# Attention and pooled multi-head attention on one core: keys, values, scores and pooling laid out anew

## The edit

Layer 0 keeps its arithmetic. f and g's weights and the folded weights are padded to 128 columns and rows; all four images' first projections and scores are issued early, in banks of their own; keep_g is on VectorE for all four. In layer 1:

- Keys and values: the pooled map is written into `xz`, twice, with e (the head's parity) choosing which pixels are kept beside zeros; one matmul of 256 columns and one of 128 give keys with rows on partitions, and the values. A stream transpose (`turn_kv`) turns the keys, and POOL adds the bias into `k_heads`.
- The values get their bias on VectorE (`bias_v`), are stored to a DRAM buffer `v_d`, and two DMAs load them from there into their rows of `v_heads`, in pieces of 64 bytes. SyncE does this for all images ahead of the results' stores.
- Scores: eight matmuls for an image, each of 32 rows and 128 columns, into four banks (`bk_s`), j choosing rows and bank. Units u hold two of the banks. The transposes go to the upper half of the same banks.
- Pooling: image 0 on VectorE, images 1 to 3 on POOL.
- attend_1 writes each product three times (102 columns in place of 34).
- The order on every engine is written out anew.

```diff
+            sp.wait_ge(v_ones, E)
+            for b in range(B):
+                sp.wait_ge(vb_kept, b + 1)
+                sp.dma_start(v_d[b], v_rows[:, b, :]).then_inc(v_out, 16)
+                sp.wait_ge(v_out, 16 * (b + 1))
+                for e in range(E):
+                    sp.dma_start(v_heads[e * M:(e + 1) * M, b, :, :, e, 0:D].rearrange("m j s d -> m (j s) d"),
+                                 v_d[b].rearrange("(h e p) (g d) -> e (p g) h d", e=E, p=PP, d=D)[0]).then_inc(v_in, 16)
...
+            def pool_1(b):
+                pool.wait_ge(y_kept, b + 1)
...
+                step(po.tensor_tensor(rows_sum[:, b], y_rows[:, :, 0, :], y_rows[:, :, 1, :], ALU.add))
+                step(po.tensor_tensor(rows_sum[:, b], rows_sum[:, b], y_next[:, :, 1, :], ALU.add))
...
+                step(po.tensor_tensor(sums, cols[:, :, :, 0], cols[:, :, :, 1], ALU.add))
+                step(po.tensor_tensor(sums[:, :, 0:PW - 1], sums[:, :, 0:PW - 1], cols[:, :, 1:PW, 0], ALU.add))
+                mean_to_xz(po, b, 0).then_inc(pooled_pool, 1)
+                mean_to_xz(po, b, 1).then_inc(pooled_pool, 1)
...
-                for gk in range(G):
-                    last = mm(out[:, :, gk, :], l_("wkv")[:, gk * KV:(gk + 1) * KV], xp[:, b, :], start=True, stop=True)
...
+                mm(bk_z[:, 0:4 * C].rearrange("n (v e c) -> n v e c", v=2, e=E)[:, :, 0, :], xz[:, b, 0, :], l_("wkv"),
+                   start=True, stop=True)
+                mm(bk_z[:, C:2 * C], xz[:, b, 1, :], l_("wkv")[:, 0:C], start=True, stop=True).then_inc(kv_ps, 1)
...
-                mm(bk_s1[s][:, :], q_heads[:, b, s].rearrange("c i p -> c (i p)"),
-                   k_heads[:, b, s].rearrange("c e j m -> c (e j m)"), start=True, stop=True).then_inc(s1_ps, 1)
...
+                for s in range(HALF):
+                    for j in range(J):
+                        rows = slice(j * Q, (j + 1) * Q)
+                        last = mm(s_bank(j)[:, s * P:(s + 1) * P], q_heads[rows, b, s, :],
+                                  k_heads[rows, b, s, :], start=True, stop=True)
+                        if s == HALF - 1 and j % 2 == 1:
+                            last.then_inc(s1_ps, 1)
...
+            def attend_1(b, u):
+                if b == 0 and u == 0:
+                    pe.wait_ge(v_ones, E)
+                pe.wait_ge(v_in, 16 * E * (b + 1))
+                pe.wait_ge(pt1_kept, U * b + u + 1)
+                for j in range(2):
+                    for s in range(HALF):
+                        last = mm(o_ps_unit[u][:, j * HALF + s].rearrange("n r e v -> n r (e v)"), pt1[:, b, u, j, s, :],
+                                  v_heads[:, b, 2 * u + j, s].rearrange("m e v -> m (e v)").unsqueeze(1)
+                                  .to_broadcast([P, THRICE, E * VW]), start=True, stop=True)
...
+            def turn_kv(b):
...
+                v.transpose(k_raw[:, b].rearrange("c x k p -> c x (k p)"),
+                            bk_z[:, 0:2 * C].rearrange("n (e x d) -> n x e d", e=E, d=D)).then_inc(kv_turned, 1)
+
+            def bias_v(b):
+                dve.wait_ge(kv_ps, b + 1)
+                v.tensor_tensor(v_rows[:, b, :], bk_z[:, 2 * C:3 * C], l_("bv"), ALU.add).then_inc(vb_kept, 1)
```

More of the change, by code:

```diff
@@ L225, in _ @@
[L225 to L233, removed]
@@ L411, in conv_1_last @@
+            def conv_1_last(u):
+                pe.wait_ge(o_turned, LAST + u + 1)
+                mm(res_bank_last[u][:, 0:P], l_("wo1"), o_cols[:, LAST, u * P:(u + 1) * P], start=True,
                    stop=True).then_inc(res_ps, 1)
-            def fill(times):
-                pe.wait_ge(warm_clear, 1)
-                for _ in range(times):
-                    mm(bk_k[:, 0:P], warm[:], warm[:], start=True, stop=True)
             fill(WARM)
+            weights_1()
             project_fg(0)
-            weights_1()
@@ new lines, in _ @@
+            pe.wait_ge(q_turned, 1)
+            keys_values(0)
+            turn_0(2, 0)
+            turn_0(2, 1)
+            conv_0_v(1)
+            pe.wait_ge(kv_turned, 1)
+            pe.wait_ge(vb_kept, 1)
+            values_0(2)
+            pe.wait_ge(pt0_kept, 3)
+            pe.wait_ge(pt0_kept, 4)
+            pe.wait_ge(pt0_kept, 5)
+            pe.wait_ge(pt0_kept, 6)
+            scores_1(0)
+            pe.wait_ge(v0_kept, 3)
+            values_0(3)
+            turn_0(3, 0)
@@ new lines, in _ @@
+            pe.wait_ge(y_kept, 2)
+            conv_0_x(2)
+            pe.wait_ge(v0_kept, 4)
+            queries(1)
+            conv_0_v(2)
+            turn_1(0, 0)
+            pe.wait_ge(q_turned, 2)
+            keys_values(1)
+            pe.wait_ge(y_kept, 3)
+            conv_0_x(3)
+            turn_1(0, 1)
+            turn_0(3, 1)
+            pe.wait_ge(kv_turned, 2)
+            pe.wait_ge(vb_kept, 2)
+            queries(2)
+            pe.wait_ge(pt1_kept, 2)
+            scores_1(1)
@@ new lines, in _ @@
+            conv_0_v(3)
+            pe.wait_ge(pt0_kept, 7)
+            attend_1(0, 0)
+            pe.wait_ge(pt0_kept, 8)
+            attend_1(0, 1)
+            pe.wait_ge(q_turned, 3)
+            keys_values(2)
+            turn_1(1, 0)
+            turn_1(1, 1)
+            pe.wait_ge(kv_turned, 3)
+            pe.wait_ge(vb_kept, 3)
+            queries(3)
+            pe.wait_ge(pt1_kept, 4)
+            scores_1(2)
+            pe.wait_ge(y_kept, 4)
+            conv_1(0)
+            pe.wait_ge(o_kept, 1)
@@ new lines, in _ @@
+            attend_1(1, 0)
+            pe.wait_ge(o_kept, 2)
+            attend_1(1, 1)
+            pe.wait_ge(q_turned, 4)
+            keys_values(3)
+            turn_1(2, 0)
+            turn_1(2, 1)
+            pe.wait_ge(pt1_kept, 6)
+            scores_1(3)
+            pe.wait_ge(res_kept, 1)
+            conv_1(1)
+            pe.wait_ge(o_kept, 3)
+            attend_1(2, 0)
+            pe.wait_ge(o_kept, 4)
+            attend_1(2, 1)
+            turn_1(3, 0)
+            turn_1(3, 1)
@@ L740, in _ @@
-            for s in range(HALF):
-                norm_1(LAST, s)
-                turn_o_last(s)
+            max_0(2, 1)
+            pool_1(0)
+            rsum_0(2, 0)
+            turn_q(0)
+            rsum_0(2, 1)
+            bias_v(0)
+            turn_kv(0)
+            max_0(3, 0)
+            max_0(3, 1)
+            rsum_0(3, 0)
+            max_1(0, 0)
+            sub_1(0, 0)
+            max_1(0, 1)
+            turn_q(1)
+            sub_1(0, 1)
+            rsum_0(3, 1)
+            turn_kv(1)
@@ new lines, in _ @@
+            bias_v(1)
+            turn_q(2)
+            max_1(1, 0)
+            sub_1(1, 0)
+            max_1(1, 1)
+            sub_1(1, 1)
+            norm_1(0, 0)
+            bias_v(2)
+            turn_kv(2)
+            norm_1(0, 1)
+            turn_o(0)
+            turn_q(3)
+            max_1(2, 0)
+            max_1(2, 1)
+            sub_1(2, 0)
+            sub_1(2, 1)
+            result(0)
+            bias_v(3)
+            turn_kv(3)
+            norm_1(1, 0)
+            norm_1(1, 1)
```

726 lines of the change are left out of this document (348 added, 378 removed).

## The computation

```python
# layer 0: self-attention, one head, 256 pixels
f, g, hv = xf @ wf + bf, xf @ wg + bg, xf @ wh + bh        # 16, 16, 64 channels
beta = softmax(einsum('bnd,bmd->bnm', g, f))
att = gamma * ((beta @ hv) @ wo + bo) + xf
y = relu(batchnorm(concatenate([att, xf]) @ wc + bc))
# layer 1: 8 heads of 16, keys and values from the pooled map
qt = (y @ w_q + b_q).reshape(BS * 8, 256, 16)
xp = avg_pool_3x3_s2_same(y)                               # 64 pooled pixels
kt = (xp @ w_k + b_k).reshape(BS * 8, 64, 16)
vt = (xp @ w_v + b_v).reshape(BS * 8, 64, 16)
out = softmax(qt kt^T / 4) @ vt
return out.reshape(BS, 16, 16, 128) @ w_o + b_o + y
```

## The kernel as it stood

| | us |
|---|---|
| runs of the kernel | 57.48, 56.75, 57.28 |
| median | 57.28 |
| span of the profiled execution | 55.1 |
| median less span | 2.2 |

### Profiler output for the unedited kernel

The page is one execution under the profiler, slowest core; times in us unless marked ns, Lnnn a source line. Parts: engine busy times, 40 slices in busy tenths (PEclk is TensorE's granted clock), DMA queues, the critical chain, the costliest instruction groups (busy, mean ns, idle before and its releaser), DMA issues.

```text
span 55.1 us, 960 instructions
## 1 busy us (share of the span) xinstructions
PE 50.0 (91%) x320; PEld 39.5 (72%) x320; DVE 39.4 (71%) x114; ACT 30.3 (55%) x75; POOL 13.6 (25%) x25
## 2 busy tenths in 40 slices
PE   2999999999999999999999999999999998589620
PEld 2956678978875488999668999947899942559410
DVE  1005289429595499959889988989996889997930
ACT  4603076745689979998407998532975800443000
POOL 6999990000570000093000019100021000000000
PEclk9999999999999999999999999999999999999996
DMA  0799400000000000000000000000001100002311
GB/s 0 172 291 366 164 12 0 0 0 0 0 12 0 0 0 0 0 6 6 0 0 0 0 0 12 0 0 0 0 0 53 42 0 0 0 0 78 112 48 48
DMA packets 1300, 1.96 MB, mean 36 GB/s; under 512 B 144, under 2 KB 912, under 8 KB 1296
## 3 DMA queue, kind: packets, MB, share of 16 engines
q1 hardware_dynamic: 1296, 1.91, 10.7%
HBM read 1.38 MB, written 0.52 MB: 35 GB/s over the span
## 4 chain that ended last, share of the span: by engine, by line
PE 84%; DVE 9%; ACT 1%; issue 1%
PE bk_o L391 11%; PE bk_k L350 9%; PE bk_s1a L370 7%; PE bk_k L416 7%; PE bk_y L323 6%; PE bk_s1b L370 5%; PE bk_fg L266 4%; PE bk_s0a L300 4%; PE bk_s1b L376 4%; PE bk_fg L338 4%; PE bk_y L319 3%; PE bk_s0b L300 3%; DVE d L640 3%; PE bk_y L357 3%; PE bk_s0a L310 2%; PE bk_s1a L376 2%
## 5 line engine op out<-in xcount | busy, mean ns | idle before, releaser
L520 ACT ACTIVATE p<-d 128x512 f32<-128x512 f32 x8 | 5.0, 630 | 7.8 <-DVE d L640 7.7
L238 POOL TENSOR_TENSOR p0n<-p,rsum 128x256 f32<-128x256 f32 x6 | 3.5, 612 | 20.9 <-DVE rsum L596 20.9
L391 PE MATMUL bk_o<-v_heads,pt 128*128 128x34 f32 x56 | 6.9, 276 | 0.0
L391 PEld LDWEIGHTS bk_o<-v_heads,pt 128*128 128x128 f32 x56 | 6.6, 192 | 0.1
L350 PE MATMUL bk_k<-xp,late 128*80 128x64 f32 x64 | 5.3, 235 | 0.0
L515 ACT COPY k_heads<-k_rows 32x128 f32<-32x128 f32 x16 | 4.7, 296 | 0.7
L350 PEld LDWEIGHTS bk_k<-xp,late 128*80 128x80 f32 x64 | 4.9, 151 | 0.3 <-DVE xp L605 0.2
L416 PE MATMUL bk_k<-warm 128*128 128x128 f32 x14 | 3.8, 431 | 1.1 <-DVE warm L680 1.1
L623 DVE COPY k_heads<-k_rows 32x128 f32<-32x128 f32 x16 | 4.4, 277 | 0.3
L370 PE MATMUL bk_s1a<-k_heads,q_heads 128*128 128x512 f32 x8 | 4.3, 615 | 0.1
L416 PEld LDWEIGHTS bk_k<-warm 128*128 128x128 f32 x14 | 3.0, 307 | 1.8 <-DVE warm L680 1.1
(11 more groups left out here) (115 smaller groups left out, 107.5 us busy)
## 6 DMA issues: line engine op xcount, KB each, us to landing
late<-in_late SPq DMA_DIRECT2D x1, 522.5 KB, 5.7
x_rest<-in_x_rest SPq DMA_DIRECT2D x1, 384.0 KB, 4.8
out_t<-res SPq DMA_DIRECT2D x3, 128.0 KB, 1.8
prep<-in_prep SPq DMA_DIRECT2D x1, 291.5 KB, 2.9
first<-in_first SPq DMA_DIRECT2D x1, 153.5 KB, 2.2
out_t<-res SPq DMA_DIRECT2D x2, 64.0 KB, 1.6
```

What stands on the lines that cost most here:

```text
L238: nc.gpsimd.tensor_tensor(p0n[:, b, t, :], p0[:, b, t, :], rsum0[:, b, t:t + 1].to_broadcast([P, N]), ALU.mult).then_inc(p0_pool, 1)
L391: last = mm(o_ps[b][s][:, k * 2 * VW:(k + 1) * 2 * VW], pt1[:, b, s, k, :], v_heads[:, b, s * 2 + k % 2].rearrange("m h v -> m (h v)"), st ...
L520: sc.activation(p1[:, b, s, :], d1[:, b, s].rearrange("n h m -> n (h m)"), ACT.Exp, scale=1.0 / TEMP).then_inc(exp1_done, 1)
```

## Measured

The kernel now needs 12.4% less time.

The changed kernel takes 50.16 us (median of four runs, 49.65 to 50.62) against 57.38 for the kernel before on the same chip: a ratio of 0.876, 95% interval 0.865 to 0.886. Ratios and their intervals compare only executions within 1.5% of the fastest of their kernel; 50.62 and 58.84 are left out here, 51.66, 50.11 and 50.38 further down. The profiled execution took 49.65 us with a span of 47.6, so 2.05 us lie outside the span. The forecast was 49.9, and 47.7 for the span.

What follows compares the result with a forecast made beforehand. Bound: one image after the other, scores_1 waiting for the previous image's transpose copies. scores_1(0) at 18.0, three periods 18.5, scores_1(3) at 36.5, result 45.8, span 47.7, plus 2.2 outside: 49.9 us; range 46.8 to 54.2.

Steps and rivals of the forecast that it cites:

- Start: Everything ahead of image 0's second-layer scores: scores_1(0) at 18.0 us, before 17.61; ends 17.3 and 19.5.
- S: Time of an image's eight scores_1 matmuls on PE, four on different rows: 1.0 us, ends 0.44 and 1.76.
- So PE stops being the bound: After scores_1(0) PE has some 23 us of work left, where 35 us lay before, so it no longer bounds.
- The ring: From one image's scores_1 to the next, through max, subtract, exp, transposes and copy in turn: 5.93 us.
- Additions to the ring: Work queued into it: image 0 about 0.4 us, image 1 about 0.5 (bias_k(2) behind pool_1(3)); image 2 saves 0.2.
- pool_1 on POOL: Pooling of images 1 to 3 on POOL: 2.5 us with the waits, ends 0.7 and 3.7.
- Values' trip: Values' bias, store to DRAM and two loads, ahead of attend_1: 5.5 us, between 3.9 and 6.7, hidden.
- Rival B: The values' trip through DRAM sets the pace, small chunks costing double: trip 10 us, kernel about 55; chance 0.06.
- Tail: From scores_1(3) at 36.5 us to the result's end at 45.8, then 1.94 to the span's end.
- A: scores_1's four row groups run one after the other: 52.9 us, or 55.3 with pool_1 near its upper end; chance 0.13.
- C: Granted clock falls to half (1.2 GHz) from 18 us on: slower than before, 73 us at most; chance 0.07.
- D: The ring is tighter, with S = 0.44 and pool_1 short: 46.6 us; chance 0.08.

Runs made afterwards that it cites:

- the attends cut: Four attend_1 matmuls an image instead of eight, against the changed kernel: 49.44 us.
- the full-height kernel: The changed kernel with its score matmuls reading all 128 rows instead of 32 each: 54.56 us.
- the kernel with three stores: The changed kernel with the values' store to DRAM done three times, each waiting for the one before, ahead of the loads: 58.88 us.

## Afterwards

### Why the prediction was right, point by point

The sum came out at 49.9 for 50.16 and the span at 47.7 for 47.6, but that closeness is luck, by terms that cancel: the start was 1.1 us too short, the periods 1.2 too long, the tail 0.2 too long. Of the signs that it named, scores_1(0) within 17.3 to 19.5, scores_1 every 6 us and v_heads ahead of attend_1 came true; "or PE still full", a sign of being wrong, came true as well, up to 30 us.

- **Start**, forecast 18.0, measured 19.11. PE began at 4.11 (forecast 4.3) and scores_0(0,0) at 6.69 in PE's timeline (6.7), but turn_0(0,0) at 10.46 for 9.3, which is the whole error. The term that was off is the 2.6 us between these two: the forecast let the half-speed matmuls end too early. "scores_0(0,0) 0.8" took 0.96, and scores_0(0,1) and values_0(0), in PE's queue behind it, were slow too: 3.77 us in all. With project_fg(0) first it was 2.69, as forecast. The cause named for the upper end of 19.5, that matmuls stay slow for the idle time, is what the edits of the start point to: without the gap scores_1(0) comes at 16.97 to 17.59, the kernel before having it at 17.54.
- **S**, forecast 1.0, measured 0.66 (0.73 with its latency): a mis-sized term, 0.3 too long in each image. By the rate of the Trainium skill (TensorE: Matmul & The Clock Gate, Part 3: Packing small matmuls), 3.07, it would have been 0.57, an estimate; here it is 2.8, on smaller matmuls than the page's.
- **"So PE stops being the bound"** is the step that failed. The 23 us of PE work behind scores_1(0) was about right, but it isn't free to lie anywhere: the last transposes of an image stand in PE's queue behind conv, attend, keys and values. From scores_1 to scores_1 that is 0.73 + 0.63 + 1.76 + 0.46 + 0.22 + 0.45, then 1.08 for the two copies and 0.06 between: 5.39, the third period of 5.40. With conv_0_v (1.06) in place of conv_1 it is 5.82, the second. In the first, PE is busy for 6.00 of 6.00 us.
- **The ring**, forecast 5.93, is real and takes 5.29 for image 2 with the attends cut: S and its drain took 0.75 for 1.2, max and subtract 1.92 for 2.78, since the second subtract lies beside exp, and two copies stand in it, 1.24, where the forecast had one, 0.62. It comes second. Because the arms lie so close (the third period 5.40 through PE and 5.29 through max; the second 5.82 through PE and 5.74 through POOL's keys), the wrong one gave nearly the right number.
- **Additions to the ring**: the 0.5 for the keys' bias of image 2 behind pool_1(3) was nil in the kernel itself; that arm came to hold the second period as soon as the attends were cut.
- **pool_1 on POOL**, forecast 2.5: from 20.13 to 22.57, 2.44 us in POOL's timeline, and in no chain.
- **Values' trip**, forecast 5.5 and hidden: 4.8 and hidden, with 1.2 us left for image 3 where 6.4 − 5.5 = 0.9 was forecast. Rival B's 10 us isn't seen: a load of 64-byte pieces, 32 KB, lands in 2.6 us. The "two packets" for each chunk were a misreading: the 288 packets of the earlier trace rows belong to two stores of 64 KB, and the two loads of an image show 1,056 packets, one for each of the 1,024 chunks and 32 more, not 2,112.
- **Tail**, forecast 9.3 to the result's end, measured 9.13, by another path: the chain goes from the first unit's copy, done at 41.03, to its attends, and the second unit's copy lies beside them. Then 2.09 to the end, forecast 1.94.
- **Rivals.** A (S = 1.76) is what the full-height kernel does, 54.56 for the 52.9 that it was priced at: its start was at 19.80 for the 18.0 of the sum, which is the difference and a little more. B and C didn't occur, but B lies only some 1.2 us away, and in the kernel with three stores C followed from it. D's smaller S came true, its 46.6 didn't, since another arm held the period.
- **Two sums**: 27.1 for three periods before was measured as 26.7. The chances of "faster" add up to 0.90 from the parts that it names, not 0.88; nothing hangs on it.

What the gain of 7.2 us consists of, as far as shown: some 4.2 the row groups, 1.5 the pooling on POOL, each by taking it out of the changed kernel. The rest, among it the fewer matmuls for keys and values, the value turns that are gone, first-layer work moved ahead and the new orders, no run takes apart. The DMA of the values, of which no version without it was tried, is hidden. The start gives some 2 us away, and the kernel with project_fg(0) first takes them back in most executions.

### What to carry to other kernels

Before calling an engine free because its work per period is less than the period, follow its queue: what the critical chain needs from it may stand behind work that isn't urgent, and then the queue is the bound, as here for a PE that was busy for 5.2 of 6 us. Where several arms of a loop lie within a few per cent, cutting one shows next to nothing (0.00 and 0.11 us here); cut two together before concluding that neither matters. And a step that waits for a load should stand behind work that doesn't, above all at the kernel's start, where a gap of half a microsecond here cost two in most executions.

### What was not expected of the hardware

- A gap of 0.55 us ahead of full speed goes with matmuls at double duration for some 4 us more (256 columns 0.85 to 0.96 us until 8.7 us; without the gap 0.43 from 4.8 us on). The clock column reads 1.00 throughout, because the trace has no clock record before full speed. Executions near 48 us and near 50 us are two groups.
- Behind 4.70 us in which PE was busy for 1.36, the granted clock fell to 0.50 and stayed there for about 10 us, through stretches in which PE was busy for 1.94, 1.65 and at last all of 3.00 us.
- A 64 KB store took 1.54 us in most places and 2.5 to 3.7 where a 16 KB packet of the instruction queue ran beside it: a sixteenth of its packets waited until that one had ended.
